# Relational graph layer on one core: six buffers of fetched rows and sixteen of x, rows of the gather cleared by ScalarE

**Profile.** The page is one execution under the profiler, slowest core; times in us unless marked ns, Lnnn a source line. Parts: engine busy times, 40 slices in busy tenths (PEclk is TensorE's granted clock), DMA queues, the critical chain, the costliest instruction groups (busy, mean ns, idle before and its releaser), DMA issues. The chain is left out here.

```text
span 1391.8 us, 28331 instructions
## 1 busy us (share of the span) xinstructions
PE 1130.7 (81%) x9095; PEld 925.2 (66%) x9095; DVE 947.3 (68%) x2811; ACT 880.1 (63%) x1889; POOL 847.2 (61%) x828
## 2 busy tenths in 40 slices
PE   1563999788997989997588928888888888888885
PEld 0452678676786767886477727777777776777774
DVE  7688749587495874973365327777777777777774
ACT  1412878588775887876578835666655666665563
POOL 2005757566576765777477167767766776676650
PEclk9965899989999999999799959999999999999998
DMA  5131556965478654765678438989988888888852
GB/s 122 47 91 55 146 145 192 212 169 156 135 186 219 179 149 137 187 170 162 201 227 266 160 108 257 299 288 296 300 289 287 286 292 292 291 291 290 295 191 86
DMA packets 136245, 283.65 MB, mean 204 GB/s; under 512 B 28452, under 2 KB 84150, under 8 KB 135606
## 3 DMA queue, kind: packets, MB, share of 16 engines
q0 software_dynamic: 45056, 108.54, 29.5%
q1 hardware_dynamic: 76980, 122.09, 28.9%
q10 hardware_dynamic: 14066, 51.21, 9.2%
HBM read 198.78 MB, written 106.69 MB: 219 GB/s over the span
## 5 line engine op out<-in xcount | busy, mean ns | idle before, releaser
L468 POOL DMA_INDIRECT xg<-in_x_dram,gidx x416 | 449.4, 1080 | 313.1 <-DVE gidx L704 120.8
L489 POOL DMA_INDIRECT yw<-y_by_slot,wbeg_i x392 | 387.4, 988 | 187.4 <-issue 131.1
L1258 ACT ACTIVATE sel<-sel,wgt 128x128 f32<-128x128 f16 x784 | 337.2, 513 | 231.6 <-DVE wgt L884 231.6
L923 PE MATMUL pY<-W,hT 128*128 x1664 | 441.4, 389 | 13.1 <-ACT yb L1238 11.6
L923 PEld LDWEIGHTS pY<-W,hT 128*128 128x128 f32 x1664 | 290.9, 195 | 42.3 <-issue 18.7
L1224 ACT ACTIVATE h<-xg,nmr,rstd 128x256 f32<-128x256 f32 x416 | 246.6, 593 | 20.4 <-DVE nmr L746 20.4
L1050 PE MATMUL pT<-identf,h 128*128 128x128 f32 x832 | 167.6, 284 | 50.7 <-ACT hT L1231 47.2
L1238 ACT ACTIVATE yb<-pY 128x512 f32<-128x512 f32 x208 | 124.2, 597 | 131.5 <-PE pY L923 106.1
L923 PE MATMUL pT<-yw,sel 128*128 128x256 f32 x784 | 193.7, 390 | 0.1
L923 PE MATMUL pY<-yw,sel 128*128 128x256 f32 (+1 forms) x784 | 191.8, 387 | 0.0
L732 DVE BATCH_NORM_STATS2 st<-xg 128x6 f32<-128x256 f32 x416 | 162.6, 413 | 22.2 <-DMA xg<-in_x_dram,gidx 21.3
(11 more groups left out here) (210 smaller groups left out, 1439.9 us busy)
## 6 DMA issues: line engine op xcount, KB each, us to landing
y_by_slot<-yb SPq DMA_DIRECT2D x208, 258.0 KB
xs<-in_x_dram SPq DMA_DIRECT2D x97, 512.0 KB, 6.5
out_dram<-ob ACTq DMA_DIRECT2D x97, 512.0 KB, 6.7
ST<-digits SPq DMA_DIRECT2D x4, 2734.4 KB
xg<-in_x_dram,gidx POOLq DMA_INDIRECT x416, 3.7
yw<-y_by_slot,wbeg_i POOLq DMA_INDIRECT x392
W<-in_L_gnn_weights_dram SPq DMA_DIRECT2D x2, 896.0 KB, 14.2
ST<-digits SPq DMA_DIRECT2D x4, 195.3 KB
```

The costliest lines, as they stand in the source:

```text
L468: pool.indirect_dma_start(xg[:, k, :], None, x, bass.IndirectOffsetOnAxis(ap=gidx[:, c:c + 1], axis=0), bounds_check=last_node, oob_is_err ...
L489: pool.indirect_dma_start(yw[0:CAP, j, w, :, :].rearrange("p r c -> p (r c)"), None, y_dram[:, :], bass.IndirectOffsetOnAxis(ap=wbeg_i[0:C ...
L923: return pe.matmul(o, a, b, skip_group_check=True, **k)
L1258: act.activation(sel[:, s % 2, a, :], sel01[:, s % 3, :, a], ACT.Copy, scale=wgt[:, s % 2, a:a + 1]).then_inc(s_sel, 1)
```

**Old kernel.**

| what | before |
|---|---|
| median of three runs | 1391.34 us |
| the profiled execution: its time, its span | 1393.21 us, 1391.8 us |
| busy: TensorE, VectorE, ScalarE, GpSimd | 1130.7, 947.3, 880.1, 847.2 us |
| first and last sum matmul of the last stage | 829.5, 1378.2 us |
| memset of xg on GpSimd | 6.55 to 10.90 us |
| VectorE's first instruction behind its wait for all initial values | 24.32 us |
| first instruction of ScalarE after its table load | 25.11 us |
| waits of VectorE for fetched rows from 800 to 1380 us | 24.8 us in 3 waits |
| gather of xg, issue to landing, median | 3.7 us |
| store of out, load of xs, issue to landing, median | 6.7, 6.5 us |

**Reference program.**

```python
h = maximum(layernorm(x), 0)
index = src * 7 + edge_type
sums  = segment_sum(h[dst], index)           # one segment for each (node, type)
cnt   = segment_sum(ones, index)
mean  = sums / maximum(cnt, 1)[:, None]
out   = x + mean.reshape(N, 7 * 256) @ weights    # weights: 1792 x 256
```

**Change tried.** The last stage has six buffers of fetched rows in place of eight, and sixteen of x in place of twelve. VectorE and ScalarE each fill half of the `yw` buffers with a neutral row before the first use, so each fills three in place of four. GpSimd's memset of `xg` (20 rows of 256 f32 per partition) is replaced by ten copies of zeros by ScalarE, ahead of its other work, and the first gather waits for them.

```diff
-RS = 8
-XR = 12
+RS = 6
+XR = 16
...
+        s_xclear = sem("s_xclear")
...
-        INITS = 11
+        INITS = 10
...
-            for t, val in ((xg, 0.0), (gkey, -1.0)):
+            for t, val in ((gkey, -1.0),):
                 pool.memset(t[:], val).then_inc(s_init, 1)
...
                 if c == 0:
                     pool.wait_ge(s_init, INITS)
+                    pool.wait_ge(s_xclear, R // 2)
...
             act.preload_act_table_set("sqrt_and_others")
+            act.wait_ge(s_init, 3)
+            for n in range(R // 2):
+                act.activation(xg[:, 2 * n:2 * n + 2, :].rearrange("p k c -> p (k c)"), zeros16[:, :], ACT.Copy
+                               ).then_inc(s_xclear, 1)
             act.wait_ge(s_const, CONSTS)
             act.wait_ge(s_init, INITS)
```

**Outcome.** New time over old: 1.0507, so slower.

| | before | after |
|---|---|---|
| median | 1392.34 us (1388.15 to 1393.60, 4 runs) | 1465.62 us (1448.93 to 1468.26, 4 runs) |
| profiled execution: time, span | 1393.21, 1391.8 us | 1465.30, 1463.9 us |
| granted clock, mean of the span | 0.943 | 0.923 |

The ratio is 1.0507, with a 95% interval of 1.0425 to 1.0588: the change costs 73 us. The profiles show a loss of 77 us in the last stage; against it stands a gain of about 4 us in the preparation.

A forecast was written before the change was run, and what follows sets the result against it. The last stage's relay between VectorE and TensorE, 5.65 us a block, was taken as the bound; late fetches add 0.46 us a block over 92 blocks, 42 us on 1391 us, giving 1433 us, range 1402 to 1475.

The forecast's parts named there:

- the lead of the fetches: Last stage: six buffers leave 2.87 us from fourth fetch issue to landed rows, against 14.2 us with eight, so VectorE waits.
- 8.43 us plus one landing: Last stage, two blocks: 0.24 store to first issue, 3.77 to fourth issue, landing, 4.42 from names to end of add_x.
- Landing was put at 3.8 us: Last stage: fourth fetch's landing beside x load and output store, estimated 3.8 us, giving 0.46 us a block, 42 us in all.
- the 3.7 us of the gathers of xg: Median of the gathers of xg, 3.7 us, which the forecast cited as near its landing estimate of 3.8 us.
- a fixed relay between VectorE and TensorE: Last stage: one block's 5.65 us is a fixed handover between these engines, with no VectorE wait for rows in the steady part.
- The memset is worth nothing: Preparation: removing GpSimd's 4.35 us memset of xg gains nothing; it ended at 10.90 us, VectorE's wait came after 24 us.
- Four more x loads bring nothing, or cost a microsecond or two: Ahead of the last stage: nothing waited for x, so no gain, or a microsecond or two lost against last stores of y.
- The way to no change at all: Last stage: fourth fetch lands inside 2.87 us or VectorE makes up the wait; stays 1391 us; within half a per cent 0.10.

**Why the prediction was right in its direction and short in its size.**

**The main cause is the lead of the fetches.** A buffer of fetched rows is refilled only when add_x of its block has ended. With six buffers, 2.87 us were left from the issue of a block's fourth fetch to the moment VectorE wants the rows; landing (the time from that issue until all rows are there) takes longer, so VectorE waits. That was the forecast, and it holds: with the kernel before, its eight buffers and all of its memory left as they were, a release six blocks back instead of eight alone made it 1466.6 us, against 1465.6 for the whole change. With the whole change kept and the buffers released when TensorE has summed the block, 5.2 us earlier, it was 1389.1 us.

**The size was short: 42 us forecast, 73 measured (77 lost in the last stage, about 4 gained at the start).** The forecast had two blocks last 8.43 us plus one landing, which is 0.46 us a block above the 5.65 us of before, for 92 blocks. Its terms:

- Landing was put at 3.8 us. That size was right: by the trace's records of landings the median over the 92 blocks was 3.80 us and the mean 3.96; over the 46 blocks in which VectorE waited, the median from the fourth issue to the read of the rows was 3.93 us. In the stretch from 1257.5 to 1312.5 us, where the clock was 1.00, nine blocks took 55.0 us, 6.11 us each, 0.46 us more than 5.65: exactly the term of the sum. But the reason given, the 3.7 us of the gathers of xg in another stage, doesn't carry it, and there was luck in it. In the kernel before, these same fourth fetches took 5.1 us by their median, with which the forecast's own sum gives about 100 us. They came down to 3.8 us only at the slower pace, at which the DMA engines were 77% busy in place of 90%.
- The parts of the 8.43 us held. From names to the end of add_x, put at 4.42 us, it took 4.35 to 4.43 us in all blocks but two, and the fourth issue came 3.77 us after the first in most.
- The step that failed is "a fixed relay between VectorE and TensorE": the 5.65 us were to stay what they were, with one landing, the same in every block, as all that is added. In the trace the clock granted to TensorE falls from 1.00 to 0.50 at 18 places between 850 and 1440 us, while before it was 1.00 throughout from 840 to 1380 us. In fourteen blocks the sum matmuls, which take 3.9 us, took 5.2 to 5.7 us, and behind each of the 18 falls VectorE waited 1.5 to 2.4 us for pD in place of 0.62. These waits grew by 26.6 us in the whole stage, beside 47.3 us of waits for rows. From 907.3 to 1054.8 us, where this comes every third block or so, 22 blocks took 147.5 us, 6.70 us each. And the landings scatter: 5.19, 5.81 and 6.54 us occur. A long one delays the next block too, and a short one gives nothing back. The Trainium skill, "TensorE: Matmul & The Clock Gate", section "What's actually happening", has the slow clock as the default state, which activity lifts. The trace agrees: 0.50 after an idle time of 3.07 us.

How the rest divides can be estimated from the trace. Let add_x of a block end 5.65 us after that of the block before it, or 0.27 + 3.77 + landing + 4.38 us after that of the block two before it, whichever is later. Over 92 blocks this adds 42 us with every landing at 3.8 us; 50 us with every landing at the mean of 3.96 us; 55 us with the landings as measured (in 12 blocks some records of the landing are missing, and the last one there is was taken); 60 us with the issues as late as some were (why they were isn't shown); and 75 us with the longer waits for pD. Measured were 75 us over these blocks. With only the release put six blocks back, the same steps, but for that with the mean, give 42, 53, 59 and 79 us, and measured were 81. So by this estimate some 13 us are landings that were not all 3.8 us, 5 us late issues, and 14 us the slow clock: less than the 26.6 us of its waits, as a block that TensorE holds up has less to wait for its rows. It takes the landings as they were measured, and no run shows the clock's part alone: an attempt to hold the clock with matmuls in TensorE's idle time failed (1457 us with six a block, 1476 us with twelve).

**"The memset is worth nothing" was wrong.** The argument looked only at the wait for initial values, which VectorE reaches at 24 us, long after the memset. But VectorE's first instruction on the inputs took 5.86 us beside the memset, where its like take 0.42 us, and it ended 0.29 us after GpSimd's last memset, before and after the change; the next one came 4.3 us earlier after it. The clearing by ScalarE alone brought 1388.6 us, 4.0 us less (ratio 0.9972, interval 0.9956 to 0.9987). The Trainium skill, "SBUF — State Buffer", section "SBUF: two separate sides", says that VectorE (in some of its instructions) and GpSimd take turns at one pair of ports, which is held for a whole instruction. The trace agrees as far as those two ends go; it doesn't show the ports.

**"Four more x loads bring nothing, or cost a microsecond or two" held as far as the runs can tell.** With both sizes of the change and the release by the sums the ratio is 0.9971, and with the old sizes and the clearing by ScalarE alone 0.9972. Both intervals are some 2 us wide to either side, so a cost of one microsecond could hide in them.

**The way to no change at all didn't come true.** It needed landings inside 2.87 us, or a VectorE that makes its waits up from other idle time. The shortest landing of the 92 blocks was 3.04 us, and none of these blocks took less than 5.60 us, so nothing was made up.

**What to carry to other kernels.**

The number of buffers buys lead time: count, from a trace, the time from the last issue of a refill to the first read of it, with the buffers that are left, and compare it with the landing under load. If it doesn't fit, look at which instruction frees the buffer: here the last reader was TensorE, and the wait for VectorE's add_x held each buffer back by 5.2 us, nearly a whole block of 5.65. A wait that a change puts on TensorE's path can cost more than its own length, as TensorE can come back from it at half its clock: here by estimate 14 us of the 75. And a formula with one landing for all blocks comes out short where landings scatter: by the same estimate the mean landing in every block costs 50 us, and the landings as they came cost 55.

**What the runs showed of the hardware.**

- TensorE's granted clock fell from 1.00 to 0.50 behind an idle time of 3.07 us, and also where VectorE's wait for rows was only 1.16 us and TensorE's own idle time 1.99 us, while an idle time of 2.52 us at 1153.85 us didn't bring it. Six matmuls of 128x128x128 f16 a block in the idle time raised the mean from 900 to 1100 us from 0.92 to 0.96, and twelve no further.
- A VectorE instruction on 100x500 int32, whose like take 0.42 us, took 5.86 us beside GpSimd's small instructions and its memset of 128x5120 f32, and 1.84 us without that memset. ScalarE wrote the same 128x5120 in 5.31 us, from 2.39 to 7.70 us, and VectorE's instruction ended with GpSimd's work, at 7.35 us, and not with ScalarE's.
- Landings were longer where the DMA engines were busier: with six buffers released late the median of all fetches was 4.3 us with engines 77% busy from 900 to 1100 us, with eight and the clearing alone 5.5 us at 92%.
